# A routing batch's place directly behind its choice in the loop of a fused attention and expert kernel

### What does this kernel compute?

```python
x = x + linear_attention(layernorm(x))            # causal inside a chunk of 128, state across chunks
y = layernorm(x)
scores = softmax(y @ gate_w.T)                    # 8 experts
idx = top_k(scores + gate_b, 2)                   # the choice
cw = sum over both of one_hot(idx) * scores[idx]
routed = sum_e cw[e] * (swiglu((y @ w1[e].T + b1[e]) * (y @ w3[e].T + b3[e])) @ w2[e].T + b2[e])
out = x + routed + shared(y)
```

### What was edited?

In the loop, VectorE does `route_place` directly behind `route_choice`, ahead of the residual and the causal product, and `route_logits` ahead of `rsqrt`. TensorE does `place` ahead of `scores`. ScalarE does `route_exp` ahead of `feature_k`. `AHEAD` gets one empty entry, so that the first-norm statistics of batches 11 to 15 are made in other passes: pass 3 makes none, passes 4 to 8 make one batch each.

```diff
-AHEAD = [[0], [1], [2, 3, 4], [5, 6, 7], [8, 9, 10], [11, 12], [13], [14], [15]]
+AHEAD = [[0], [1], [2, 3, 4], [5, 6, 7], [8, 9, 10], [], [11], [12], [13], [14], [15]]
...
                 feature_q(i)
                 if i >= 1:
                     seed_of(i + 1)
+                if i >= 3:
+                    route_exp(i - 3)
                 feature_k(i)
                 if i >= 1:
                     to_state(i - 1)
-                if i >= 3:
-                    route_exp(i - 3)
                 if i + 1 < NB:
                     norm1(i + 1)
                 to_v1(i)
...
                 features_q(i)
+                if i >= 3:
+                    route_logits(i - 3)
                 if i >= 1:
                     rsqrt(i + 1)
-                if i >= 3:
-                    route_logits(i - 3)
                 features_k(i)
                 if i < 3:
                     norm_stats(i + 2, 0)
                 else:
                     route_choice(i - 3)
+                    route_place(i - 3)
                 if i >= 1:
                     residual(i - 1)
                 diagonal(i)
                 if i >= 3:
-                    route_place(i - 3)
                     norm_stats(i + 2, 0)
                 norm_stats(i + 2, 1)
...
                 else:
                     if i + 1 < NB:
                         turn_xn(i + 1)
+                    if i >= 3:
+                        place(i - 3)
                     scores(i)
-                if i >= 3:
-                    place(i - 3)
                 if i >= 2:
                     turn_yn(i - 2)
```

### Where does the old version spend its time?

One profiled execution on the slowest core, in us unless ns is written; L12 is line 12 of the kernel. 1 busy time (PEld: TensorE's weight loads), 2 busy tenths in 40 slices (PEclk: granted clock), 3 DMA queues, 4 the chain that ended last, 5 costly groups with the idle time before them and its releaser, 6 DMA issues.

```text
span 423.7 us, 8755 instructions
## 1 busy us (share of the span) xinstructions
PE 402.0 (95%) x2348; PEld 290.5 (69%) x2348; DVE 367.7 (87%) x1381; ACT 302.8 (71%) x706; POOL 265.8 (63%) x294
## 2 busy tenths in 40 slices
PE   7899899999999989799999999999999999999993
PEld 6578787789998884456565656677777868655551
DVE  5899999999999999889999877888787888888984
ACT  4779788899999945546777777778777787754311
POOL 4000677777777777777777777777777777773000
PEclk9999999999999999999999999999999999999998
DMA  7992129322223228743777768886778875114999
GB/s 224 307 247 43 62 71 178 101 84 77 75 78 106 77 77 242 214 142 113 196 214 200 203 186 279 282 266 195 264 228 278 285 244 199 47 54 151 416 378 271
DMA packets 61457, 77.93 MB, mean 184 GB/s; under 512 B 8928, under 2 KB 42592, under 8 KB 61408
## 3 DMA queue, kind: packets, MB, share of 16 engines
q1 hardware_dynamic: 52960, 59.92, 48.3%
q0 software_dynamic: 8448, 17.45, 11.8%
HBM read 50.45 MB, written 26.72 MB: 182 GB/s over the span
## 4 chain that ended last, share of the span: by engine, by line
PE 67%; DVE 23%; ACT 4%; issue 3%; DMA 1%; SPq 0%; DVEq 0%; ACTq 0%
PE bank L1184 31%; PE bank L1210 10%; PE bank L1179 8%; PE bank L1043 5%; DVE stats L635 4%; PE bank L1129 2%; DVE acc L682 2%; PE bank L1206 2%; DVE mv L642 2%; DVE arena L659 2%; PE bank L1097 1%; DVE r_idx L709 1%; DVE a_all L671 1%; PE bank L1160 1%; PE bank L1113 1%
## 5 line engine op out<-in xcount | busy, mean ns | idle before, releaser
L987 POOL DMA_INDIRECT res<-o_all,ids_of x136 | 134.0, 985 | 41.5 <-issue 40.6
L981 POOL DMA_INDIRECT disp<-ynb_all,slot x96 | 94.1, 981 | 67.6 <-DVE slot L741 39.4
L1184 PE MATMUL bank<-xT,wt 128*128 128x512 f32 x160 | 75.3, 593 | 0.0
L1184 PE MATMUL bank<-ynT,shared_w 128*128 128x512 f32 x128 | 59.4, 598 | 0.0
L558 ACT ACTIVATE o_all<-o_all,xg_all 128x128 f32<-128x128 f32 x136 | 43.2, 390 | 0.2
L1184 PEld LDWEIGHTS bank<-xT,wt 128*128 128x128 f32 x160 | 27.3, 191 | 19.1 <-issue 15.5
L981 POOL DMA_INDIRECT disp<-xg_all,slot x32 | 32.1, 1004 | 9.8 <-issue 9.8
L832 DVE SCALAR_TENSOR_TENSOR act<-lin,glu 128x512 f32<-128x512 f32 x50 | 35.1, 702 | 1.6
L1184 PEld LDWEIGHTS bank<-ynT,shared_w 128*128 128x128 f32 x128 | 22.8, 193 | 19.6 <-issue 19.1
L549 ACT ACTIVATE glu<-gate_act 128x512 f32<-128x512 f32 x50 | 31.3, 626 | 1.4 <-DVE gate_act L814 1.1
L543 ACT ACTIVATE xT<-bank 128x512 f32<-128x512 f32 x34 | 20.3, 598 | 15.5 <-PE bank L1043 15.0
(11 more groups left out here) (226 smaller groups left out, 988.2 us busy)
## 6 DMA issues: line engine op xcount, KB each, us to landing
wt<-wpack SPq DMA_DIRECT2D x20, 386.0 KB, 4.0
arena<-wpack SPq DMA_DIRECT2D x20, 386.0 KB, 4.5
xg_all<-disp SPq DMA_DIRECT2D x25, 260.0 KB, 4.2
ynb_all<-wpack SPq DMA_DIRECT2D x16, 386.0 KB
acc<-in_x SPq DMA_DIRECT2D x16, 256.0 KB, 5.6
arena<-res SPq DMA_DIRECT2D x8, 512.0 KB, 8.7
out<-acc SPq DMA_DIRECT2D x16, 256.0 KB, 4.2
ynb_all<-ynb_all SPq DMA_DIRECT2D x12, 256.0 KB, 2.7
```

Source lines behind the costliest of these rows:

```text
L981: pool.indirect_dma_start(out=disp, out_offset=bass.IndirectOffsetOnAxis(ap=slot[:, n, k, c:c + 1], axis=0), in_=ynb[b][:, k, c], in_offse ...
L987: pool.indirect_dma_start(out=res, out_offset=bass.IndirectOffsetOnAxis(ap=ids_of[:, j % 16, c:c + 1], axis=0), in_=o_sb[j % NO][:, c], in ...
L1184: pe.matmul(bank[k][:], w[:, k * P:(k + 1) * P], x, start=True, stop=True).then_inc(up_mm, 1)
```

### How fast was the old version?

| | |
|---|---|
| median of 3 runs | 427.42 us (425.14 to 428.30) |
| profiled execution, its own time | 425.45 us |
| its span in the profile | 423.7 us |
| busy share of the span | PE 95%, DVE 87%, ACT 71%, POOL 63% |
| chain that ended last, by engine | PE 67%, DVE 23%, ACT 4%, issue 3% |
| chain from 52 to 72 us: starts of `onehot` (L712) | 52.00, 61.73, 71.55 us |
| chain from 128 to 153 us: starts of `onehot` (L712) | 133.73, 142.88, 152.18 us |
| 100 to 112 us: busy | PE 12.00, DVE 11.33, ACT 11.36, POOL 8.95 us |
| 184 to 196 us: busy | PE 12.00, DVE 10.37, ACT 6.79, POOL 8.95 us |

### What was expected?

It took TensorE (busy all of a pass) and VectorE (some 94%) to leave almost no room for new waits, closing a ring through the k projection. Terms of 5, 5.5, 7, 3 and about 1 us were summed to 21: 447 us, 436 to 455.

### What happened to the run time?

Run time went up by 2.8%.

| | before | after |
|---|---|---|
| median | 426.49 us (425.14 to 428.30, 4 runs) | 438.65 us (438.59 to 438.72, 4 runs) |
| ratio to before, 95% interval | | 1.028 (1.024 to 1.031) |
| profiled execution, its span | 423.7 us | 437.0 us |
| busy us: PE, DVE, ACT, POOL | 402.0, 367.7, 302.8, 265.8 | 407.8, 367.9, 303.0, 265.3 |
| chain: PE, DVE, ACT, issue | 67%, 23%, 4%, 3% | 59%, 29%, 6%, 5% |

What follows compares the result with a forecast made beforehand.

Steps and rivals of the forecast that it cites:

- The k exponentials wait for r_lg: ScalarE: r_lg ends at 113.58, k exponentials had begun at 112.32; k features and choice come about 0.9 us later.
- TensorE waits for the choice ahead of the scores: TensorE: scores had begun at 107.37, choice ended at 107.85; with first delay and place matmuls, scores begin about 1.8 us later.
- that slack is gone, and the k projection begins about 1.9 us later: VectorE: place's work, about 0.85 us plus 0.4 us waiting, delays the causal product, which ended 109.75; k projection began 110.39.
- the ring: Loop: the late k projection feeds the same pass's logits, so the delay is paid each pass: about 10.5 instead of 8.76 us.
- feeds the logits of the same pass: Loop: reason given why the k projection, about 1.9 us late, closes a ring paid in each pass.
- The pass: Loop: a pass takes about 10.5 us instead of 8.76; passes 9 to 12 add 4 x 1.8 = 7 us.
- the exponential's way: ScalarE: routing exponential waits for r_lg and four rsqrt operations, ends near 112.9; k features and choice about 0.9 us later.
- Passes with a batch's statistics: Loop: about 11.5 us per pass; passes 4 to 6 add 3 x 1.7 = 5, passes 7 and 8 2 x 2.7 = 5.5.
- the last three passes of the loop: End of loop, passes with tables: they add 2 x 1.6 = 3 us.
- Pass 3: Loop: gains what its eight statistics cost but pays the waits, about 1 us.
- the forecast's other side: VectorE's and ScalarE's idle gaps absorb delays, pass 3 saves 2 us: 425.5 us; chances 0.03 faster, 0.04 within 1%.
- Behind the loop nearly all stays: Behind the loop: TensorE is busy throughout, so nearly all of the 21 us stays.

### Why was the prediction right on the side, too high on the cost, and wrong on the way?

The main cause of the 12.2 us: in each pass from the fourth on (pass 3 in the count from 0), engines that had no time to spare wait for the routing. The larger part is the routing exponential ahead of ScalarE's k exponential: it makes VectorE wait 0.79 us for the k features' input in each pass, and with the exponential alone put back the kernel took 429.1 us instead of 438.65. The smaller part is the place, ahead of the scores on TensorE and its row numbers ahead of the causal product on VectorE: with it alone put back on both engines the kernel took 432.1 us. With neither early, and only the statistics spread, it took 426.7. The logits' maximum ahead of `rsqrt` was not put back alone. In the passes without first-norm statistics (9 to 12) the two join into a ring, from the choice over scores, q projection, q features, row maxima, exponential and k features to the next choice, of 10.1 us where a pass took 8.76.

- Slower, 447 us with 436 to 455 as the range: slower was right and 438.65 us lies in the low end of the range, but the cost was put too high: 21 us were summed (its terms give 21.5), 14.4 us show in the trace by the end of the routing, and 12.2 us in the medians. The profiled run of the kernel before is 1.0 us under its median, which is the difference between the spans' 13.3 and the medians' 12.2; the 1.1 us between 14.4 and 13.3 came back in the end stage, where the results' loads, which hang on GpSimd, were only 9.4 us late. In the traces the gain lies behind VectorE's last addition (4.6 us to the end instead of 5.8), where the stores of the output land in 3.5 us in the median instead of 4.2. That the loads, done earlier, leave them the DMA engines is read from this; no run isolates it.
- The k exponentials wait for r_lg (the logits less their maximum), and the k features come 0.9 us later: right. The trace has the row (0.79 us of waiting on VectorE in each pass), and putting the routing exponential alone back behind the k exponentials brought 9.5 us.
- TensorE waits for the choice ahead of the scores: right, 0.69 us per pass. With the exponential put back, the wait at the weight load falls from 0.93 to 0.25 us, since the choice then comes earlier.
- The failed step: "that slack is gone, and the k projection begins about 1.9 us later", which put the ring through the place's work on VectorE, the causal product and the k projection. The reason given, that the k projection "feeds the logits of the same pass", holds for TensorE's order only: the logits' matmul stands behind it and reads the normed tokens and the gate weights, not its result. With VectorE's order alone put back, the causal product ended 1.07 us ahead of the k projection and the pass still took 10.11 us; the kernel took 437.4 us. The ring of these passes runs through scores, transposes and q projection. Both ways are nearly equally long in the changed kernel (its causal product ends 0.15 us ahead of the k projection), which is why the wrong one gave a pass of nearly the right length: that was luck.
- The pass: 10.5 us was forecast, 10.11 measured. The terms were a little large: the exponential's way 0.8 and not 0.9 us, and the scores began about 1.5 us later in a pass and not 1.8 (from 0.30 us ahead of the choice's start to 0.37 us behind it, and the choice itself 0.8 us later). VectorE waits 0.24 us for the counts and not 0.4.
- Passes with a batch's statistics: 11.5 us forecast, 10.64 measured, the largest error. The forecast added 1.0 us to the ring for the statistics, which is right for a pass that VectorE sets (with only the statistics spread, pass 7 took 9.72 instead of 8.70 us). But the ring leaves VectorE idle 1.34 us in a pass (0.79, 0.24 and 0.31 us ahead of three of its instructions), and the statistics fill a part of that: they add 0.53 us. These passes are VectorE's list plus its waits: 9.72 us with neither move, 10.05 with the places early, 10.31 with the exponential early, 10.64 with both. Over passes 4 to 8 this is some 4 us of the 7 us between the sum and the trace; passes 9 to 14 make up about 2 more, and pass 3 one. In the forecast the last three passes of the loop count as two, 2 x 1.6 us. Passes 13 and 14 measured 1.22 and 1.14 us more, and pass 15 0.15 more, so the third would have added nearly nothing.
- Pass 3: a net loss of 1 us was forecast. Its choice came 0.53 us late and it was 0.58 us shorter: together nothing. The lighter pass saves 2.03 us when the statistics alone are spread, and passes 7 and 8 give back 2.06. So the forecast's other side (a saving of 2 us in pass 3 that carries the kernel to 425.5 us) had its saving right and its payment missing: 426.7 us against 426.4.
- Behind the loop nearly all stays: right. The lateness is 14.2 us at the last choice of the loop, 14.4 at the last choice of all, and 14.5 us near 400 us.

### What carries over to other kernels?

Where each engine runs one list in order, follow a moved wait all the way round to the same instruction in the next pass before pricing it, and look for every such way: what counts is the longest of them, and here two differed by only 0.15 us. Moving the use of a result ahead in an engine's list makes everything behind it wait as well: here the k exponentials, which had no need of the routing, came 0.8 us later. And work moved into a pass that waits already is cheap up to the idle time there (0.53 us), while in a pass that its engine sets it is paid in full (1.02 us).

### What did the runs show that was not expected?

The engine with the longest list per batch was not the one that set the loop. GpSimd spent 0.96 us on a send and 0.30 us between two, 10.1 us for the eight of a batch, against passes of 8.76 us; it ran behind the loop with sends in hand, made its last one at 209 us in both kernels, and took the longer passes without loss. So a loop slower by 14.2 us delayed the loads behind its scatters by only 9.4 us.

A wait of 0.79 us in VectorE's list lengthened the pass by only 0.59 us (9.35 against 8.76), though the trace showed no idle time on it in that pass before: some 0.2 us lay between its rows.

The two kernels with both moves late had the widest spread of times: 424.8 to 430.9 us (17 runs) for the kernel before and 424.6 to 428.4 (10 runs) with the statistics alone, while each of the other four kernels stayed within 0.9 us. In the two profiled runs of the former the stores of the output follow the loads without a gap, in those of the latter they do not. Whether that makes the spread is not shown.
